# The gated stage of a convolution kernel: the third sum and the projected sums copied out of PSUM by ScalarE instead of VectorE

## The chip, the cores and the metric

The kernel runs on one core of one Trainium2 chip. The metric is the device time of one execution in microseconds (us). Engines are named as in the profile: PE (TensorE), DVE (VectorE), ACT (ScalarE), POOL (GpSimd) and SP (SyncE, which here only issues DMAs).

## The reference, cut to what matters

The program has four layers on a tensor of 4 images x 48 channels x 256 x 256. The change touches only the last one, a gated feed-forward with a patch-wise Fourier filter:

```python
h = jnp.einsum('bchw,oc->bohw', x, w_in)                 # 48 -> 192 channels
h = conv(h, w_dw, 3x3, 'SAME', groups=192)               # depthwise
x1, x2 = jnp.split(h, 2, axis=1)
h = jax.nn.gelu(x1, approximate=False) * x2
y = jnp.einsum('bchw,oc->bohw', h, w_out)                # 96 -> 48 channels
...                                                      # 8x8 patches, rfft2, * fft_w, irfft2
x = x + y                                                # layer input is group-normalised
```

## The kernel before, in words

`gated_phase` computes everything up to and including the product with `w_out`; `filter_phase` after it does the patch filter. The two linear steps in front of the gate are folded into one set of weights, so that a row pair of `h` comes from matmuls over normalised input rows. Two rows of output share work: the kernel computes **four sums** m[0] to m[3] and forms m[0]+(m[1]+m[2]) and (m[1]-m[2])-m[3].

The work goes in 4 batches (images) of 32 **strips** of 8 rows. A strip has two **halves** (h = 2u and 2u+1; j = 0 and 1), a half has three **tiles** in the order 2, 0, 1 (x_c, x_a, x_b). A tile is 24 matmuls into its own two PSUM banks `four[tile]`.

Each engine has its own in-order queue, with semaphores between them.

- PE (lines 1245 to 1261): for each half three tiles, each waiting until DVE has emptied that tile's banks (`taken`). After the even half of strip u it runs `project(b, u - 1)`: 32 short matmuls with `w_out` into `px_sum[0]` and `px_sum[1]`, which wait for `gated` of both halves of strip u-1. So the gate of an odd half must be done by the time that PE has gone through the next (even) half.
- DVE (lines 1306 to 1341): for each tile five instructions: copy of m[2] to `second` (1315), `both` = m[1] + and - second (1317, 1318), then two sums into the output rows (1322, 1323). After the third tile four products make the gate (1336, 1337, 1336, 1337), whose two inputs both lie in SBUF. In even halves two copies move the projected sums out of PSUM into `stage` (`move`, 1295).
- ACT (lines 1266 to 1283): for each half two Gelu (1269 on x_c, 1271 on x_a), each after DVE has finished that tile. After those of an odd half it runs `rs.prepare` for the strip two further on: for even strips `norm` first (lines 695 to 707: normalise 16 new rows), then, after POOL's sums are there, a rounding copy of them (727, "own high").
- POOL (lines 739 to 759): per strip four instructions that form sums of rows (754), and, after ACT's rounding copy, one long subtraction that makes the low part (758, "own low"). All read two SBUF operands.
- SP: per strip the DMAs that shift "own" to "next", every second strip a load of raw rows, every fourth a store of `stage`, which waits for `moved`.

Each batch ends with `project` and `move` of its last strip, the stores, and only then the shifting DMAs of the next batch's first strip, since SP's queue is in order.

Of the kernel before, what the change touches and what calls it, by code (L numbers as in the profile page):

```python
# [21 lines left out]
ALU = mybir.AluOpType  # L22
# [571 lines left out]
NSTRIP = H // STRIP  # L594
SLOTS = 2
# [4 lines left out]
class RowStream:  # L600
# [111 lines left out]

    def prepare(self, act, b, u):

        if u == 0:
            self.norm(act, b, 0)
        if u % 2 == 0:
            self.norm(act, b, u // 2 + 1)
        if self.plain:
            self.wait_rows(act, b, u)  # L720
            rows = self.block[u // 2 % 2][:, STRIP * (u % 2):STRIP * (u % 2) + self.rows, :]
        else:
            self.ph.hold(act, self.summed, AHEAD + NSTRIP * b + u + 1)
            rows = self.sums4[:, :, :]

        self.ph.hold(act, self.conved, self.per * (NSTRIP * b + u + 1))
        self.nc.scalar.copy(self.parts["own", "high"][u % SLOTS][:, :, :], rows).then_inc(self.rounded, 1)  # L727
# [441 lines left out]
def gated_phase(nc, p, src, scale, shift, mixed):  # L1169
# [6 lines left out]
    with Phase(nc, "gf") as ph:  # L1176
        NH = 2 * NSTRIP
        NC = 2 * C
        G = W // 32
        TILES = (2, 0, 1)  # L1180
        HN = 2 * PAIRS
        rs = RowStream(nc, ph, src, scale, shift, 2 * len(TILES))
        four = [[ph.ps(f"four{t}{j}") for j in range(2)] for t in range(3)]
        px_sum = [ph.ps(f"px_sum{j}") for j in range(2)]
        second = ph.sb("second", [128, HN])
        both = ph.sb("both", [128, 2, HN])
        x_a = [ph.sb(f"x_a{k}", [128, 2, HN]) for k in range(2)]
        x_b = ph.sb("x_b", [128, 2, HN])
# [4 lines left out]
        w_out = ph.sb("w_out", [128, 2, NC])  # L1193
        stage = [ph.sb(f"stage{k}", [128, NC, G * QS]) for k in range(2)]
        taken, gelued, gated, mid = ph.sem("taken"), ph.sem("gelued"), ph.sem("gated"), ph.sem("mid")
        projected, moved = ph.sem("projected"), ph.sem("moved")
        w_in, zeroed = ph.sem("w_in"), ph.sem("zeroed")
        stored = [ph.sem(f"stored{k}") for k in range(2)]
# [4 lines left out]
        @block.sync  # L1203
        def _(sp):
            sp.dma_start(w_out[:, :, :], p["w_out"]).then_inc(w_in, 16)
            def store(b, q):
                ph.hold(sp, moved, 2 + 2 * NSTRIP * b + 2 * QS * (q + 1))
                sp.dma_start(mixed[:, :, bass.ds(QB * b + q, 1), :].rearrange("p m q n -> p m (q n)"),
                             stage[q % 2][:, :, :]).then_inc(stored[q % 2], 16)

            def before_load(b, hb):
                rs.wait_normed(sp, b, hb)
                if hb >= 4 and hb % 2 == 0:
                    store(b, hb // 2 - 2)

            def last_stores(b):
                store(b, QB - 2)
                store(b, QB - 1)

            rs.sync(sp, before_load, last_stores)  # L1220
            for k in range(2):
                sp.wait_ge(stored[k], 16 + 16 * QB * B // 2)
# [40 lines left out]
        @block.scalar  # L1263
        def _(act):
            act.wait_ge(rs.cleared, 1)
            def batch(b, last):
                for h in range(NH):
                    act.wait_ge(taken, 3 + 3 * NH * b + 3 * h + 1)
                    nc.scalar.activation(gelu_c[h % 2][64:128, :, :], x_c[h % 2][0:64, :, :], ACT.Gelu).then_inc(gelued, 1)
                    act.wait_ge(taken, 3 + 3 * NH * b + 3 * h + 2)  # L1270
                    nc.scalar.activation(x_a[h % 2][:, :, :], x_a[h % 2][:, :, :], ACT.Gelu).then_inc(gelued, 1)
                    if h % 2 == 1:
                        u = h // 2 + SLOTS
                        if u < NSTRIP:
                            rs.prepare(act, b, u)
                        elif not last:
                            rs.prepare(act, b + 1, u - NSTRIP)

            for u in range(SLOTS):
                rs.prepare(act, 0, u)  # L1280
            with act.Fori(0, B - 1) as b:
                batch(b, False)
            batch(B - 1, True)

        @block.vector
        def _(dve):
            def move(b, s):

                q, sq = s // QS, s % QS
                if sq == 0:  # L1290
                    dve.wait_ge(stored[q % 2], 16 * (QB // 2 * b + q // 2 + 1))
                out = stage[q % 2][:, :, :].rearrange("p m (g s) -> p g m s", s=QS)
                for j in range(2):
                    dve.wait_ge(projected, 4 + 2 * NSTRIP * b + 2 * s + j + 1)
                    nc.vector.tensor_copy(out[:, 4 * j:4 * j + 4, :, sq],
                                          px_sum[j][:, 0:4 * NC].rearrange("p (g m) -> p g m", g=4)).then_inc(moved, 1)

            for k in range(2):
                nc.vector.memset(hid_c[k][0:64, :, :], 0.0).then_inc(zeroed, 1)
            dve.sem_inc(taken, 3)  # L1300
            dve.sem_inc(gated, 2)
            dve.sem_inc(projected, 4)
            dve.sem_inc(moved, 2)
            for k in range(2):
                dve.sem_inc(stored[k], 16)
            with dve.Fori(0, B) as b:
                for h in range(NH):
                    k, u, j = h % 2, h // 2, h % 2
                    for n, tile in enumerate(TILES):
                        out = {0: x_a[k], 1: x_b, 2: x_c[k]}[tile]  # L1310
                        v = 3 * NH * b + 3 * h + n
                        m = [four[tile][t // 2][:, (t % 2) * HN:(t % 2 + 1) * HN] for t in range(4)]
                        rs.wait_conved(dve, b, 3 * h + n)
                        dve.wait_ge(taken, 3 + v)
                        nc.vector.tensor_copy(second[:, :], m[2]).then_inc(mid, 1)
                        dve.wait_ge(mid, 2 * v + 1)
                        nc.vector.tensor_tensor(both[:, 0, :], m[1], second[:, :], ALU.add)
                        nc.vector.tensor_tensor(both[:, 1, :], m[1], second[:, :], ALU.subtract).then_inc(mid, 1)
                        dve.wait_ge(mid, 2 * v + 2)

                        dve.wait_ge(gated, NH * b + h + (2 if tile == 1 else 1))
                        nc.vector.tensor_tensor(out[:, 0, :], both[:, 0, :], m[0], ALU.add)
                        nc.vector.tensor_tensor(out[:, 1, :], both[:, 1, :], m[3], ALU.subtract).then_inc(taken, 1)
                    dve.wait_ge(projected, 2 * NSTRIP * b + 2 * u + 2)

                    def hid(t, lo, hp):
                        w = t[u % 2][lo:128, :, :].rearrange("p g (w h x) -> p (g w) h x", w=2, h=2)[:, :, hp]
                        return w.rearrange("p a (i j) -> p i a j", j=HALF)[:, 2 * j:2 * j + 2]

                    def px(t, lo, hp):  # L1330
                        return t[lo:128, hp, :].rearrange("p (i a j) -> p i a j", i=2, j=HALF)

                    dve.wait_ge(gelued, 2 * NH * b + 2 * h + 2)
                    dve.wait_ge(taken, 3 + 3 * NH * b + 3 * h + 3)
                    for hp in range(2):
                        nc.vector.tensor_tensor(hid(hid_c, 64, hp), px(gelu_c[k], 64, hp), px(x_c[k], 64, hp), ALU.mult)
                        last = nc.vector.tensor_tensor(hid(hid_a, 0, hp), px(x_a[k], 0, hp), px(x_b, 0, hp), ALU.mult)
                    last.then_inc(gated, 1)
                    if j == 0 and u:
                        move(b, u - 1)  # L1340
                move(b, NSTRIP - 1)


QS = 4
QB = NSTRIP // QS
# [152 lines left out]
def build(nc, p, out):  # L1498
# [5 lines left out]
    with Phase(nc, "all") as ph:  # L1504
# [28 lines left out]
        with Phase(nc, "l3") as l3:  # L1533
            p["w_hid"] = [l3.sb(f"w_hid_{q}", [C2, 2, 4, 4 * C2], F32R) for q in ("high", "low")]
            kernels_phase(nc, p, ("x1", "x2"))
            gated_phase(nc, p, dram["x3"], scale, shift, mixed)
# [91 lines left out]
```

## Time and profile before

| what | value |
|---|---|
| median of 3 runs | 13144.71 us (13124.85 to 13150.98) |
| span of the profiled execution | 13144.2 us |
| gated stage in it | about 9780 to 12710 us |
| PE busy over the span | 11157.8 us (85%) |
| DVE busy over the span | 8880.5 us (68%) |
| ACT busy over the span | 2972.7 us (23%) |
| POOL busy over the span | 5287.2 us (40%) |

Busy time is the time in which an engine has an instruction of its own in work, waits for a port inside an instruction included. An instruction's start and duration in the timeline are in us; "idle before" is the time that its engine had nothing in work, with the instruction that ended it.

### The profile page before, as it was taken

To read this page: it belongs to the slowest core of one execution; us is meant where nothing else is said; L and a number is where in the kernel's file an instruction comes from. 1 tells how busy PE (TensorE), PEld (TensorE's weight loads), DVE (VectorE), ACT (ScalarE), POOL (GpSimd) and SP (SyncE) were. 2 spreads that over 40 slices of the span, in tenths; PEclk is the share of its full clock that TensorE was granted. 3 is DMA by queue.
4 is the path that set the end of the run, shared out by engine and by line. 5 is a ranking of instruction groups with operands and counts; after the bars stand their busy time and mean duration, and the time that the engine had idled before them with its cause. 6 is when DMAs were issued, how large, how long until landed. Compare 5 with 4: busy or idle time off the path is not lost. (4 is left out here: it accounts for less than half of the span.)

```text
span 13144.2 us, 246996 instructions
## 1 busy us (share of the span) xinstructions
PE 11157.8 (85%) x81544; PEld 10207.3 (78%) x81544; DVE 8880.5 (68%) x21283; ACT 2972.7 (23%) x3144; POOL 5287.2 (40%) x5685
## 2 busy tenths in 40 slices
PE   0999998999898989877598989966649999898989
PEld 0999998666698977666598977756549999898974
DVE  5444443222487989865597879955549989898974
ACT  0222222222212200033211210034432222222210
POOL 0666664333344433344344433333334444343420
PEclk9999998999999999988799999977769999999999
DMA  9666665999765656588765656579975555454559
GB/s 171 135 136 135 138 138 107 194 195 193 155 173 148 180 135 134 119 163 156 138 172 145 171 143 134 129 146 187 187 135 107 99 110 111 98 112 94 116 166 360
DMA packets 1975011, 1959.91 MB, mean 149 GB/s; under 512 B 1222908, under 2 KB 1862948, under 8 KB 1900324
## 3 DMA queue, kind: packets, MB, share of 16 engines
q1 hardware_dynamic: 1873700, 1847.67, 61.7%
q0 software_dynamic: 100352, 100.67, 5.7%
q8 instruction: 453, 7.42, 0.2%
q14 instruction: 506, 4.15, 0.1%
HBM read 806.96 MB, written 604.77 MB: 107 GB/s over the span
## 5 line engine op out<-in xcount | busy, mean ns | idle before, releaser
L568 ACT COPY lt_out<-lt_state 96x512 f32<-96x512 f32 x512 | 616.6, 1204 | 2817.6 <-DVE lt_state L270 2817.3
L758 POOL TENSOR_TENSOR gf_own_low<-gf_sums,gf_own_high 96x2080 fp32r<-96x2080 f32 x128 | 609.9, 4765 | 1539.5 <-ACT gf_own_high L727 1539.5
L238 PE MATMUL lt_sum<-lt_high,lt_w_high 96*96 96x256 f32 (+1 forms) x3072 | 608.1, 311 | 653.6 <-DVE lt_high L269 594.5
L295 POOL TENSOR_TENSOR lt_low<-lt_state,lt_high 96x256 fp32r<-96x256 f32 (+1 forms) x1024 | 673.9, 666 | 1155.9 <-DVE lt_state L270 1154.2
L238 PEld LDWEIGHTS lt_sum<-lt_high,lt_w_high 96*96 96x96 f32 (+1 forms) x3072 | 468.9, 185 | 672.0 <-DVE lt_high L269 610.9
L1254 PE MATMUL gf_four<-gf_own_high,l_w_hid_high 96*128 96x256 f32 x3072 | 883.7, 288 | 108.6 <-DMA gf_next_low<-gf_own_low 108.6
L295 POOL TENSOR_TENSOR rt_low<-rt_out,rt_high 96x128 fp32r<-96x128 f32 x1024 | 529.8, 517 | 993.1 <-DVE rt_out L270 993.1
L1254 PE MATMUL gf_four<-gf_next_high,l_w_hid_low 96*128 96x256 f32 x3072 | 874.0, 285 | 0.0
L1254 PE MATMUL gf_four<-gf_next_low,l_w_hid_high 96*128 96x256 f32 x3072 | 873.0, 284 | 0.0
L1254 PE MATMUL gf_four<-gf_own_low,l_w_hid_high 96*128 96x256 f32 x3072 | 873.0, 284 | 0.0
L1254 PE MATMUL gf_four<-gf_own_high,l_w_hid_low 96*128 96x256 f32 x3072 | 871.8, 284 | 0.0
L1254 PE MATMUL gf_four<-gf_next_high,l_w_hid_high 96*128 96x256 f32 x3072 | 871.6, 284 | 0.0
L758 POOL TENSOR_TENSOR qk_own_low<-qk_sums,qk_own_high 96x2080 fp32r<-96x2080 f32 x128 | 596.9, 4663 | 669.4 <-ACT qk_own_high L727 669.4
L973 DVE COPY qk_second<-qk_four 128x192 f32<-128x192 f32 x512 | 183.1, 358 | 1010.0 <-PE qk_four L946 1010.0
L295 POOL TENSOR_TENSOR dn_low<-dn_out,dn_high 96x128 fp32r<-96x128 f32 x1024 | 530.0, 518 | 697.5 <-DVE dn_out L270 697.5
L295 POOL TENSOR_TENSOR up_low<-up_state,up_high 96x128 fp32r<-96x128 f32 x1024 | 530.2, 518 | 642.1 <-DVE up_state L270 642.1
L269 DVE TENSOR_TENSOR lt_high<-lt_sum,lt_in 96x256 fp32r<-96x256 f32 x1024 | 424.1, 414 | 527.6 <-DMA lt_in<-right 280.2
L1159 DVE TENSOR_TENSOR va_raw<-va_sum,va_raw 96x512 f32<-96x512 f32 x256 | 175.9, 687 | 838.1 <-PE va_sum L1131 838.1
L238 PE MATMUL rt_sum<-rt_low,rt_w_high 96*96 96x256 f32 (+1 forms) x3072 | 619.8, 311 | 105.5 <-POOL rt_low L295 8.4
L758 POOL TENSOR_TENSOR va_own_low<-va_block,va_own_high 96x1300 fp32r<-96x1300 f32 x128 | 383.0, 2992 | 799.3 <-ACT va_own_high L727 799.3
L754 POOL TENSOR_TENSOR gf_sums<-gf_block 96x520 f32<-96x520 f32 x512 | 651.3, 1300 | 82.2 <-ACT gf_block L707 60.0
L269 DVE TENSOR_TENSOR rt_high<-rt_sum,rt_in 96x256 fp32r<-96x256 f32 x1024 | 635.4, 620 | 69.5 <-DMA rt_in<-up 35.0
(225 smaller groups left out, 36195.1 us busy)
## 6 DMA issues: line engine op xcount, KB each, us to landing
qk_next_high<-qk_own_high SPq DMA_DIRECT2D x256, 389.8 KB, 5.2
qk_next_low<-qk_own_low SPq DMA_DIRECT2D x256, 389.8 KB, 5.2
gf_next_high<-gf_own_high SPq DMA_DIRECT2D x256, 389.8 KB, 5.4
gf_next_low<-gf_own_low SPq DMA_DIRECT2D x256, 389.8 KB, 5.5
dn_in<-x SPq DMA_DIRECT2D x32, 3072.0 KB
down<-dn_out SPq DMA_DIRECT2D x32, 3072.0 KB, 14.2
up_in<-down SPq DMA_DIRECT2D x32, 3072.0 KB
up<-up_out SPq DMA_DIRECT2D x32, 3072.0 KB
```

Source lines behind the costliest of these rows:

```text
L238: mm = self.nc.tensor.matmul(self.sums[c][r % 2][0:C2, 0:2 * PAIRS], w[0:kk, s, :], s_[0:kk, prev, 2 * c:2 * c + 2, s:s + PAIRS], start=(n ...
L269: self.nc.vector.tensor_tensor(high, total, row_in, ALU.add).then_inc(self.rounded[c], 1)
L295: self.nc.gpsimd.tensor_tensor(self.low[0:C2, r % RING, 2 * c:2 * c + nb, 1:1 + PAIRS], state[:, 0:nb], self.high[0:C2, r % RING, 2 * c:2 ...
L568: nc.scalar.copy(step_view(outs[k][:, :], axis, BLK - 1 - r, 0, B), row).then_inc(placed, 1)
L754: last = g.tensor_tensor(self.sums4[:, 4 * t:4 * t + 4, :], d[x], d[y], op)
L758: g.tensor_tensor(self.parts["own", "low"][u % SLOTS][:, :, :], rows, self.parts["own", "high"][u % SLOTS][:, :, :], ALU.subtract).then_in ...
L973: nc.vector.tensor_copy(second[:, 0, :], m[2]).then_inc(mid, 1)
L1159: nc.vector.tensor_tensor(v, sums[g % 4][0:C2, :].rearrange("p (i k j) -> p i k j", i=4, j=HALF), v, ALU.add).then_inc(added, 1)
L1254: mm = nc.tensor.matmul(four[tile][t // 2][:, (t % 2) * HN:(t % 2 + 1) * HN], w[:, ab, t, 128 * tile:128 * tile + 128], px[:, 4 * t + 2 * ...
```

## The change

A tile's m[2] is copied to `second` by ACT (a new function `lift`, signalled by `lifted`), with two buffers instead of one; DVE waits for it and starts with the two `both` instructions. `mid` now counts DVE's second `both` instruction and frees a `second` buffer. `move` goes from DVE's queue to ACT's. `prepare` is split into `prepare_rows` (the `norm` part) and `prepare_high` (wait for POOL's sums, rounding copy). In a half ACT's queue is: lift of tile 0, in odd halves `prepare_rows`, lift of tile 1, Gelu of x_c, lift of tile 2, Gelu of x_a, in odd halves `prepare_high`, in even halves `move` of the strip before. The other phases that use `prepare` run the same instructions as before.

```diff
     def prepare(self, act, b, u):
+        self.prepare_rows(act, b, u)
+        self.prepare_high(act, b, u)
+
+    def prepare_rows(self, act, b, u):
         if u == 0:
             self.norm(act, b, 0)
         if u % 2 == 0:
             self.norm(act, b, u // 2 + 1)
+
+    def prepare_high(self, act, b, u):
         if self.plain:
...
-        second = ph.sb("second", [128, HN])
+        second = [ph.sb(f"second{k}", [128, HN]) for k in range(2)]
...
+        lifted = ph.sem("lifted")
...
+            def lift(b, h, n):
+                v = 3 * NH * b + 3 * h + n
+                rs.wait_conved(act, b, 3 * h + n)
+                act.wait_ge(mid, v + 1)
+                nc.scalar.copy(second[(3 * h + n) % 2][:, :], four[TILES[n]][1][:, 0:HN]).then_inc(lifted, 1)
+
+            def move(b, s):
+                q, sq = s // QS, s % QS
+                if sq == 0:
+                    act.wait_ge(stored[q % 2], 16 * (QB // 2 * b + q // 2 + 1))
+                out = stage[q % 2][:, :, :].rearrange("p m (g s) -> p g m s", s=QS)
+                for j in range(2):
+                    act.wait_ge(projected, 4 + 2 * NSTRIP * b + 2 * s + j + 1)
+                    nc.scalar.copy(out[:, 4 * j:4 * j + 4, :, sq],
+                                   px_sum[j][:, 0:4 * NC].rearrange("p (g m) -> p g m", g=4)).then_inc(moved, 1)
+
             def batch(b, last):
                 for h in range(NH):
+                    u, j = h // 2 + SLOTS, h % 2
+                    at = (b, u) if u < NSTRIP else (b + 1, u - NSTRIP)
+                    more = j == 1 and not (last and u >= NSTRIP)
+                    lift(b, h, 0)
+                    if more:
+                        rs.prepare_rows(act, *at)
+                    lift(b, h, 1)
                     act.wait_ge(taken, 3 + 3 * NH * b + 3 * h + 1)
                     nc.scalar.activation(gelu_c[h % 2][64:128, :, :], x_c[h % 2][0:64, :, :], ACT.Gelu).then_inc(gelued, 1)
+                    lift(b, h, 2)
                     act.wait_ge(taken, 3 + 3 * NH * b + 3 * h + 2)
                     nc.scalar.activation(x_a[h % 2][:, :, :], x_a[h % 2][:, :, :], ACT.Gelu).then_inc(gelued, 1)
-                    if h % 2 == 1:
-                        u = h // 2 + SLOTS
-                        if u < NSTRIP:
-                            rs.prepare(act, b, u)
-                        elif not last:
-                            rs.prepare(act, b + 1, u - NSTRIP)
+                    if more:
+                        rs.prepare_high(act, *at)
+                    if j == 0 and h:
+                        move(b, h // 2 - 1)
+                move(b, NSTRIP - 1)
...
-            def move(b, s):
...
+            dve.sem_inc(mid, 2)
...
-                        rs.wait_conved(dve, b, 3 * h + n)
+                        third = second[(3 * h + n) % 2]
+                        dve.wait_ge(lifted, v + 1)
                         dve.wait_ge(taken, 3 + v)
-                        nc.vector.tensor_copy(second[:, :], m[2]).then_inc(mid, 1)
-                        dve.wait_ge(mid, 2 * v + 1)
-                        nc.vector.tensor_tensor(both[:, 0, :], m[1], second[:, :], ALU.add)
-                        nc.vector.tensor_tensor(both[:, 1, :], m[1], second[:, :], ALU.subtract).then_inc(mid, 1)
-                        dve.wait_ge(mid, 2 * v + 2)
+                        nc.vector.tensor_tensor(both[:, 0, :], m[1], third[:, :], ALU.add)
+                        nc.vector.tensor_tensor(both[:, 1, :], m[1], third[:, :], ALU.subtract).then_inc(mid, 1)
+                        dve.wait_ge(mid, 2 + v + 1)
...
-                    if j == 0 and u:
-                        move(b, u - 1)
-                move(b, NSTRIP - 1)
```

## Rows read from the trace of the kernel before

**Rows 1.** Windows, 200 us mid-stage: us, then PE, PEld, DVE, ACT, POOL, PEclk, DMA
```profile
10600.00:10800.00 200.00, 196.11 (x1642) 195.29 (x1641) 187.72 (x372) 55.87 (x67) 92.76 (x46) 1.00 0.52 105
```

**Rows 2.** Waits in the stage, PE then DVE: us in total, times, longest
```profile
PE gf_px_sum L1239 <- DVE gf_hid_a L1337: 117.0, 68, 14.6
...
DVE gf_second L1315 <- PE gf_four L1254: 130.8, 23, 32.3
```

**Rows 3.** Groups by line: busy us, mean ns of one, idle before
```profile
L1336 DVE TENSOR_TENSOR gf_hid_c<-gf_gelu_c,gf_x_c 64x256 f32<-64x256 f32 x512 | 571.7, 1117 | 17.9 <-ACT gf_x_a L1271 5.8
L1337 DVE TENSOR_TENSOR gf_hid_a<-gf_x_a,gf_x_b 128x256 f32<-128x256 f32 x512 | 389.5, 761 | 6.9
L1315 DVE COPY gf_second<-gf_four 128x256 f32<-128x256 f32 x768 | 322.7, 420 | 147.6 <-PE gf_four L1254 130.8
...
L1295 DVE COPY gf_stage<-gf_px_sum 128x384 f32<-128x384 f32 x256 | 199.9, 858 | 20.4 <-PE gf_px_sum L1240 20.4
...
L727 ACT CAST gf_own_high<-gf_sums 96x2080 fp32r<-96x2080 f32 x128 | 246.2, 1923 | 19.2 <-POOL gf_sums L754 19.2
L1271 ACT ACTIVATE gf_x_a<-gf_x_a 128x512 f32<-128x512 f32 x256 | 161.7, 632 | 389.0 <-DVE gf_x_a L1323 388.9
...
L701 ACT ACTIVATE gf_block<-gf_raw,all_shift,all_scale 96x1024 f32<-96x1024 f32 x128 | 152.0, 1235 | 35.4 <-DMA gf_raw<-x 35.4
...
L705 ACT COPY gf_block<-gf_block 96x130 f32<-96x130 f32 x60 | 16.8, 280 | 0.0
```

**Rows 4.** Timeline, DVE at an odd half: start us, us, instruction
```profile
10103.52 0.42 DVE L1317 TENSOR_TENSOR gf_both<-gf_four,gf_second 128x256 f32<-128x256 f32 x1
...
10105.64 0.43 DVE L1337 TENSOR_TENSOR gf_hid_a<-gf_x_a,gf_x_b 128x256 f32<-128x256 f32 x1
10106.08 4.80 DVE L1336 TENSOR_TENSOR gf_hid_c<-gf_gelu_c,gf_x_c 64x256 f32<-64x256 f32 x1
10110.89 1.46 DVE L1337 TENSOR_TENSOR gf_hid_a<-gf_x_a,gf_x_b 128x256 f32<-128x256 f32 x1
```

**Rows 5.** Timeline, ACT and POOL at the same odd half
```profile
10103.06 0.63 ACT L1271 ACTIVATE gf_x_a<-gf_x_a 128x512 f32<-128x512 f32 x1 [1.51 <-DVE gf_x_a L1323]
10103.60 1.92 ACT L727 CAST gf_own_high<-gf_sums 96x2080 fp32r<-96x2080 f32 x1
...
10105.70 4.89 POOL L758 TENSOR_TENSOR gf_own_low<-gf_sums,gf_own_high 96x2080 fp32r<-96x2080 f32 x1 [7.06 <-ACT gf_own_high L727]
...
10110.77 1.29 POOL L754 TENSOR_TENSOR gf_sums<-gf_block 96x520 f32<-96x520 f32 x1 [0.18 <-POOL gf_own_low L758]
```

**Rows 6.** Timeline, POOL one and two strips later, and DVE's gate of the first
```profile
10131.47 4.65 POOL L758 TENSOR_TENSOR gf_own_low<-gf_sums,gf_own_high 96x2080 fp32r<-96x2080 f32 x1 [15.87 <-ACT gf_own_high L727]
...
10136.62 1.43 DVE L1337 TENSOR_TENSOR gf_hid_a<-gf_x_a,gf_x_b 128x256 f32<-128x256 f32 x1
...
10148.78 4.90 POOL L758 TENSOR_TENSOR gf_own_low<-gf_sums,gf_own_high 96x2080 fp32r<-96x2080 f32 x1 [7.07 <-ACT gf_own_high L727]
```

**Rows 7.** Timeline, PE: end of an even half, projections of two strips
```profile
10111.11 0.28 PE L1254 MATMUL gf_four<-gf_own_low,l_w_hid_high 96*128 96x256 f32 x1
10111.23 0.28 PE L1254 MATMUL gf_four<-gf_next_low,l_w_hid_high 96*128 96x256 f32 x1
10112.48 0.46 PE L1239 MATMUL gf_px_sum<-gf_w_out,gf_hid_a 128*128 128x96 f32 x2 [0.96 <-DVE gf_hid_a L1337]
...
10133.54 0.36 PE L1239 MATMUL gf_px_sum<-gf_w_out,gf_hid_a 128*128 128x96 f32 x2
```

**Rows 8.** Timeline at the end of the first batch: ACT, DVE, PE
```profile
10484.30 0.63 ACT L1269 ACTIVATE gf_gelu_c<-gf_x_c 64x512 f32<-64x512 f32 x1
10484.96 0.63 ACT L1271 ACTIVATE gf_x_a<-gf_x_a 128x512 f32<-128x512 f32 x1
...
10485.72 3.69 DVE L1336 TENSOR_TENSOR gf_hid_c<-gf_gelu_c,gf_x_c 64x256 f32<-64x256 f32 x1 [1.94 <-ACT gf_x_a L1271]
...
10508.15 0.73 PE L1239 MATMUL gf_px_sum<-gf_w_out,gf_hid_a 128*128 128x96 f32 x2 [14.57 <-DVE gf_hid_a L1337]
```

More of the change, by code:

```diff
@@ L1286, in _ @@
         def _(dve):
-            def move(b, s):
[L1289 to L1296, printed above, removed]
             for k in range(2):
```

## The prediction

> **What bounds the kernel now.** I first read the windows in the middle of the stage, then the waits of PE and DVE, and only then the timeline, because the busy shares alone mislead here. In 200 us PE is busy for 196.1 and DVE for 187.7, so both look like the bound; ACT has 55.9 [rows 1]. The waits decide: in the whole stage DVE waits for PE's tiles only 23 times and 130.8 us, in spells of up to 32 us (those lie between batches), while PE waits 68 times, 117 us, for the gate (line 1337) in front of its projections [rows 2]. So DVE never rests between batches, and PE rests a little: DVE bounds, PE is close behind.
>
> How close? POOL's long subtraction comes once a strip; every second one starts 10148.78 - 10105.70 = 43.08 us apart [rows 5, 6], so a strip takes **21.54 us**. PE alone: the projections at 10112.48 waited, the next at 10133.54 did not [rows 7], which makes **21.06 us** for a strip of PE work. What DVE work holds back is therefore 0.48 us a strip, however much is taken off DVE.
>
> The second thing to see is what DVE's time is made of. A product of the gate takes 0.43 us by itself [rows 4], but 1.12 and 0.76 on average [rows 3]: (0.69 + 0.33) x 512 = 522 us, about 4 us a strip, are waits inside the instruction. The timeline shows for what. The third product starts 0.38 us after POOL's long subtraction and ends 0.29 after it (10105.70 + 4.89 = 10110.59; 10110.88). The fourth starts 0.12 after POOL's next instruction and ends 0.29 after that one [rows 4, 5]. The product that starts 0.06 *before* POOL's (10105.64) runs in its 0.43, and POOL's then takes 4.89 instead of 4.65 [rows 4 to 6]. So whoever comes first keeps the other out. Such a blocked gate is what PE's projections wait for (0.96 us) [rows 7]. In the strips between, ACT normalises rows before its rounding copy, POOL starts later, and the gate falls into the short instructions: 1.43 for a product [rows 6], and PE does not wait.
>
> **The change part by part.** *Off DVE:* a strip loses six copies of 0.42 and two of 0.86 [rows 3]: 2.5 + 1.7 = 4.2 us. DVE's need falls to some 17.4 us against PE's 21.06, so from now on DVE follows PE tile by tile, and ends a tile soon after PE does.
>
> *On ACT:* the same eight copies. A copy of 256 columns: from 2080 and 512 columns ACT has (1.923 - 0.632) / 1568 = 0.82 ns a column, so 0.632 - 256 x 0.00082 = 0.42 us; no row shows ACT reading so much PSUM, so the bounds are the 0.28 of 130 columns and the 0.63 of 512 [rows 3]. I take 0.42, the interpolation. The moves cost 0.5 to 0.9 (PSUM, scattered writes), hidden: their `projected` comes about 3 us ahead of the next tile. ACT goes from 28% to under 50%; nothing here waits for its throughput. The load on SP is unchanged; its stores now wait for ACT's moves instead of DVE's.
>
> *New waits.* `lift` waits for PE; behind it in ACT's queue stand the Gelu, the rounding copy and thus POOL and SP's shifting DMAs. `prepare_rows` between lifts 0 and 1 takes at most 0.48 + 2 x 1.235 + 0.28, say 3.2 us [rows 3] (the first term is a short activation that I put at 0.48), against 24 x 0.12 = 2.88 us that PE needs for tile 1 [rows 7]: lift 1 is up to 0.75 late, and DVE's 1.7 us for that tile still end before tile 2. No cost. `prepare_rows` runs earlier than before, none of its DMAs is issued by it, and raw rows are loaded a strip ahead.
>
> *The order that decides.* Let 0 be the end of PE's third tile of an odd half. The lift starts 0.13 later (the delay from ACT's Gelu, 10485.59, to DVE's product, 10485.72 [rows 8]; bounds 0 and the 0.18 from ACT to POOL [rows 5]) and ends at 0.55.
> - ACT, POOL: the Gelu starts 0.03 behind it (10484.93 to 10484.96) [rows 8], and POOL's long subtraction 2.64 behind the Gelu's start (10103.06 to 10105.70) [rows 5]: **3.22**.
> - DVE: `both` starts 0.13 behind the lift; from there to the third product it is 10106.08 - 10103.52 = 2.56 [rows 4]: **3.24**.
>
> So in *every* odd half, no longer in every second strip, POOL starts 0.02 us ahead of the third product. It blocks it until 3.22 + 4.65 + 0.29 = 8.16; POOL's next instruction, at 7.87 + 0.18 = 8.05, lasts 1.29 [rows 5] and blocks the fourth until 9.34 + 0.29 = 9.63; PE hears of it at 9.76 (0.13, as from 10112.35 to 10112.48). PE has the next even half done at 72 x 0.12 = 8.64 and could start the projections at 8.48 (0.12 after the last matmul's start, which lasts 0.28) [rows 7]. It waits **1.28 us in every strip**: period 21.06 + 1.28 = 22.34, that is +0.80. Does DVE catch up? From 9.63 three tiles of 1.68 and a free gate end by 16.5, POOL's short ones by about 13.3; the next odd half's first tile comes at 22.34 - 5.76 = 16.6. So the pattern repeats.
>
> Read beside it: the Trainium skill, page "SBUF — State Buffer", sections "SBUF: two separate sides" and "Who interferes with whom", says that a DVE instruction with two SBUF inputs and a GpSimd instruction that reads SBUF share a port pair, that the one that starts first keeps it for its whole length, and that the other blocks fully. By that rule the third product, 0.02 behind, is blocked, which speaks against this change; the trace agrees at 0.38 and 0.12 behind and 0.06 ahead [rows 4, 5], and no row lies between.
>
> *Sum.* Projections 0 to 29 of a batch wait for such a gate: 30 x 4 = 120 strips x 0.80 = +96. At the end of three batches PE now waits 14.57 us for the last gate [rows 8], since DVE has fallen behind; it becomes 9.76: 3 x -4.8 = -14. There the first rows of the next batch (two normalisations, about 5.5 us) stand between lifts 0 and 1, which makes the projections of strip 30 some 0.5 later each: +2. Stores and shifting DMAs behind that stay. 96 - 14 + 2 = +84. On the profiled execution, whose span of 13144.2 is the median (13144.71) within 0.5: **13228 us**. With the bounds of the lift (-0.14, +0.21) and of its signal (-0.13, +0.05), times 120, this case spans 13196 to 13259.
>
> **The rivals.** *A, the third product slips in.* 0.02 us is less than I can read, and what counts is the moment at which each engine asks for the port, not the start of its row. Then the product ends at 3.67, POOL is held up by 0.32 (by 0.24 where the product ended 0.37 behind its start [rows 4 to 6]; here 0.45) and ends at 8.19, the fourth product at 8.48, PE hears at 8.61: a wait of 0.13. Period 21.19, 120 x -0.35 = -42, batch ends 3 x -6.0 + 2 = -16: **13086**. The side is decided by 0.02 us: it holds if POOL asks for its port later, behind its start, than DVE does.
>
> *B, no collision.* If POOL's subtraction starts 0.45 or more later than worked out, all four products (done at 4.11) are through. PE never waits: 120 x -0.5 = -60, batch ends 3 x -10.3 = -31: **13053**. Against it: both chains hang on the same lift, so a slower lift moves both. The Trainium skill, page "Perfetto Trace Analysis", section "Optimizing Scalar/DVE Operations", says that with DVE saturated it may make sense to offload work to Scalar. Taken alone that rule leads to this case; the trace agrees that DVE is saturated [rows 1, 2], but the gate's waits are not work that can be offloaded.
>
> *C, ACT's order costs more.* A lift stuck behind a rounding copy that waits for POOL's sums would hold up DVE and PE's banks. POOL needs 4.9 + 4 x 1.3, some 10 us of 22, so the sums are there 10 us early; each 0.25 us a strip would still be 30 us: over **13270**.
>
> **How the numbers follow.** Forecast 0.60, A 0.20, B 0.08, C 0.07, a mixture of the forecast and A that ends within 0.2% of before 0.05. 0.2% (26 us) is about what a measurement of this kernel can tell from no change. Faster: A and B, 0.28, less a little for A's upper edge, 0.27; same 0.06; slower 0.67. The range, 13068 to 13270, holds the forecast's own 13196 to 13259, A and the mixture: 0.85, and leaves out B and C.
>
> **What would show it.** Right: POOL's long subtractions evenly spaced at about 22.3 us; PE's wait for line 1337 in nearly all projections, about 1.1 us each, some 120 to 160 us in all; DVE's busy share down but the mean of line 1336 up, one product of 4.7 to 4.9 us in every strip; DVE waiting for lifts. Wrong: a spacing near 21.2 with the fourth product blocked instead of the third (A), or products of 0.43 throughout (B); a lift far from 0.42; PE waiting for `taken` (C).

## The result and the profile after

The changed kernel takes 13189.53 us (median; 13171.61 to 13204.09) against 13144.71 us: a ratio of **1.0035, 95% interval 1.0025 to 1.0045**. It is slower by 45 us; the forecast was 13228 us, +84 us on the profiled execution. Its profiled span is 13202.4 us, 58.2 us more than before. That execution (13204.09 us) was the slowest of the nine of the changed kernel, while the span of before, 13144.2, lies at the median of its runs; the change costs some 45 us, not 58.

First the page's busy times and, for the gated stage, the waits (engine, line, what it waited for: us in total, times, longest us). In this kernel line 1280 is the lift, 1340 the first `both`, 1359 and 1360 the gate's products, 1263 a tile's matmuls, 1248 the first line of `project`, 735 the rounding copy, 766 POOL's long subtraction.

```profile
PE 11192.7 (85%) x81544; PEld 10227.1 (77%) x81544; DVE 8537.8 (65%) x20259; ACT 3433.8 (26%) x4171; POOL 5250.1 (40%) x5685
...
ACT gf_second L1280 <- PE gf_four L1263: 972.1, 570, 27.7
DVE gf_both L1340 <- ACT gf_second L1280: 595.6, 391, 36.9
PE gf_px_sum L1248 <- DVE gf_hid_a L1360: 148.2, 123, 9.4
```

Against [rows 2] the roles are swapped: DVE now waits 391 times for a lift (and the lifts 570 times for PE's tiles), and PE waits for the gate in 123 projections instead of 68. The groups by line of DVE and ACT (xcount, then busy us and mean ns of one) and the windows of the same 200 us as [rows 1]:

```profile
L1359 DVE TENSOR_TENSOR gf_hid_c<-gf_gelu_c,gf_x_c 64x256 f32<-64x256 f32 x512 | 738.1, 1442 | 12.2
L1360 DVE TENSOR_TENSOR gf_hid_a<-gf_x_a,gf_x_b 128x256 f32<-128x256 f32 x512 | 375.2, 733 | 6.9
L1280 ACT COPY gf_second<-gf_four 128x256 f32<-128x256 f32 x768 | 285.6, 372 | 976.1 <-PE gf_four L1263 972.1
L1290 ACT COPY gf_stage<-gf_px_sum 128x384 f32<-128x384 f32 x256 | 201.2, 883 | 58.1 <-PE gf_px_sum L1249 58.1
...
10600.00:10800.00 200.00, 191.80 (x1595) 189.97 (x1594) 161.04 (x290) 85.37 (x137) 86.62 (x47) 1.00 0.47 98
```

DVE fell from 187.7 to 161.0 busy, and PE fell too, from 196.1 to 191.8. DVE lost work and PE became idler; the mean of the gate's first line rose from 1117 to 1442 ns against [rows 3]. Where the blocked product stands shows in the timeline of an odd half (start, duration, engine, line, operation; in brackets the idle time before it):

```profile
10107.71 0.37 ACT L1280 COPY gf_second<-gf_four 128x256 f32<-128x256 f32 x1 [1.87 <-PE gf_four L1263]
10107.98 0.63 ACT L1306 ACTIVATE gf_x_a<-gf_x_a 128x512 f32<-128x512 f32 x1
10108.51 1.92 ACT L735 CAST gf_own_high<-gf_sums 96x2080 fp32r<-96x2080 f32 x1
...
10108.21 0.42 DVE L1340 TENSOR_TENSOR gf_both<-gf_four,gf_second 128x256 f32<-128x256 f32 x1 [1.26 <-ACT gf_second L1280]
...
10110.32 0.43 DVE L1360 TENSOR_TENSOR gf_hid_a<-gf_x_a,gf_x_b 128x256 f32<-128x256 f32 x1
10110.76 4.80 DVE L1359 TENSOR_TENSOR gf_hid_c<-gf_gelu_c,gf_x_c 64x256 f32<-64x256 f32 x1
10115.58 1.46 DVE L1360 TENSOR_TENSOR gf_hid_a<-gf_x_a,gf_x_b 128x256 f32<-128x256 f32 x1
...
10110.61 4.68 POOL L766 TENSOR_TENSOR gf_own_low<-gf_sums,gf_own_high 96x2080 fp32r<-96x2080 f32 x1 [12.38 <-ACT gf_own_high L735]
10132.83 4.90 POOL L766 TENSOR_TENSOR gf_own_low<-gf_sums,gf_own_high 96x2080 fp32r<-96x2080 f32 x1 [12.52 <-ACT gf_own_high L735]
...
10115.97 0.28 PE L1263 MATMUL gf_four<-gf_next_low,l_w_hid_high 96*128 96x256 f32 x1
10117.17 0.46 PE L1248 MATMUL gf_px_sum<-gf_w_out,gf_hid_a 128*128 128x96 f32 x2 [0.93 <-DVE gf_hid_a L1360]
```

One lift at 10107.71 releases both chains. ACT's Gelu and rounding copy release POOL at 10110.61; DVE's six instructions (two `both`, two sums, two products) bring the third product to 10110.76. It is 0.15 us late and takes 4.80 instead of 0.43, ending 0.27 after POOL does; the fourth takes 1.46. PE hears of it at 10117.17, after 0.93 us idle. In a plain strip of the first three batches POOL's subtraction starts 22.10 us after the previous one (before: 21.54 on average), and the third product starts 0.14 to 0.16 behind POOL in 115 of 128 strips.

**Where the 58 us lie.** From the last long subtraction ahead of one batch's end to that ahead of the next, the trace before has 11235.42 - 10501.48 = 733.94 us and this one 11265.40 - 10514.74 = 750.66: +16.7. Of that 32 x 0.56 = +17.9 is the strips' period, +2.9 is one disturbed strip, of which below, and the remaining -4.1 belongs to the strips around the batch's end. From the first long subtraction to the last it is +65.8 over the four batches; the stage starts 3.3 us earlier, and what follows its last long subtraction is 4.3 shorter: 65.8 - 3.3 - 4.3 = 58.2.

**The disturbed strips.** One strip in each batch takes 24.9 to 26.6 us, and the last batch has a second one of 23.25. In four of these five the sum that makes x_b starts 0.34 us later than usual, behind DVE's own `both`; in the last batch's 24.9 the first `both` of that tile itself is 0.37 late. The second product so starts behind POOL's subtraction as well, as here in the first batch:

```profile
10177.24 4.68 POOL L766 TENSOR_TENSOR gf_own_low<-gf_sums,gf_own_high 96x2080 fp32r<-96x2080 f32 x1 [12.42 <-ACT gf_own_high L735]
...
10176.08 0.42 DVE L1345 TENSOR_TENSOR gf_x_b<-gf_both,gf_four 128x256 f32<-128x256 f32 x1 [0.48 <-DVE gf_both L1341]
...
10177.31 4.89 DVE L1360 TENSOR_TENSOR gf_hid_a<-gf_x_a,gf_x_b 128x256 f32<-128x256 f32 x1
...
10185.05 0.66 PE L1248 MATMUL gf_px_sum<-gf_w_out,gf_hid_a 128*128 128x96 f32 x2 [2.14 <-DVE gf_hid_a L1360]
```

It is 0.07 us behind, three products are blocked, and PE waits 2.14 us. The windows around the end of that wait (us; busy time of PE, PEld, DVE, ACT, POOL; granted clock; DMA share; GB/s):

```profile
10183.00:10185.00 2.00, 0.00 (x0) 0.00 (x0) 1.99 (x3) 0.00 (x0) 2.00 (x3) 1.00 1.12 195
10185.00:10187.00 2.00, 1.95 (x10) 1.96 (x10) 1.83 (x6) 0.51 (x1) 2.00 (x2) 0.54 0.72 192
10187.00:10189.00 2.00, 2.00 (x11) 2.00 (x11) 1.76 (x5) 1.33 (x4) 0.13 (x1) 0.50 1.14 196
```

PE comes back at a granted clock of 0.54 and 0.50, the level of 1.2 GHz, and from the first projection to the next tile it takes 6.8 us instead of 3.6. The last batch has two waits of 2.06 us: behind the one at 12391.87 the clock fell to 0.50, behind the one at 12438.80 it stayed at 1.00, and that strip is the one of 23.25. The five disturbed strips cost 4.5 + 3 x 2.9 + 1.2 = 14 us, which the forecast did not have.

### The profile page after: what moved, and what is told of

It reads as the page before. It is cut to its first block and busy times, and to the rows that moved or that the text cites. A ratio compares the mean times of both kernels' runs of the same rounds, so it can differ in the third digit from the quotient of the medians.

```text
span 13202.4 us, 247512 instructions
## 1 busy us (share of the span) xinstructions
PE 11192.7 (85%) x81544; PEld 10227.1 (77%) x81544; DVE 8537.8 (65%) x20259; ACT 3433.8 (26%) x4171; POOL 5250.1 (40%) x5685
## 5 line engine op out<-in xcount | busy, mean ns | idle before, releaser
L1359 DVE TENSOR_TENSOR gf_hid_c<-gf_gelu_c,gf_x_c 64x256 f32<-64x256 f32 x512 | 738.1, 1442 | 12.2
L1340 DVE TENSOR_TENSOR gf_both<-gf_four,gf_second 128x256 f32<-128x256 f32 x768 | 324.7, 423 | 604.1 <-ACT gf_second L1280 595.6
```

The costliest lines, as they stand in the source:

```text
L1340: nc.vector.tensor_tensor(both[:, 0, :], m[1], third[:, :], ALU.add)
```

## The experiments

The theories carry letters in the expectations. **T**, the forecast's: POOL's long subtraction starts just ahead of a gate product, blocks it, and PE waits for the gate. **H**: the hand-over through ACT costs, since DVE waits for each lift. **M**: the moves on ACT cost. **D**: DVE's own work is the bound, so that taking copies off it is what gains, and blocked products come second. **O**, in experiment 5: ACT's order alone decides, so that a later rounding copy gains without the copies on ACT too. Ratios are to the kernel before, on the same chip.

**1. Only the rounding copy moved later.** In the changed kernel the rounding copy, which releases POOL, goes behind the first lift of the next even half, past the odd half's gate.

```diff
                     lift(b, h, 0)
+                    if late:
+                        rs.prepare_high(act, *late)
+                        late = None
...
                     if more:
-                        rs.prepare_high(act, *at)
+                        late = at
+                        if h == NH - 1:
+                            rs.prepare_high(act, *late)
```

> The changed kernel, with ACT's rounding copy of an odd half moved behind the first lift of the next even half (at the end of a batch it stays). POOL's subtraction then starts about 5.4 us after PE's third tile, behind the gate's fourth product (done at about 4.0). Theory T (the collision of POOL's subtraction with the gate makes PE wait): products of 0.43, no wait of PE for line 1337 between batches, a strip at 20.95 to 21.1 us instead of 22.10, 13055 to 13090 us. Rival H (the hand-over of each tile from PE to ACT to DVE, 596 us of DVE waiting for lifts, delays the gates): the hand-over is the same, so the time stays at 13175 to 13205.

13046.98 us, ratio 0.9935 (0.9917 to 0.9953): 143 us less than the changed kernel by the medians, and 1.0% less by the two ratios, each to its own runs of the kernel before, though each copy is still on ACT. The trace's odd half, its windows and its waits:

```profile
10114.75 0.42 DVE L1365 TENSOR_TENSOR gf_hid_c<-gf_gelu_c,gf_x_c 64x256 f32<-64x256 f32 x1
10115.18 0.43 DVE L1366 TENSOR_TENSOR gf_hid_a<-gf_x_a,gf_x_b 128x256 f32<-128x256 f32 x1
...
10116.70 4.65 POOL L766 TENSOR_TENSOR gf_own_low<-gf_sums,gf_own_high 96x2080 fp32r<-96x2080 f32 x1 [10.87 <-ACT gf_own_high L735]
...
10600.00:10800.00 200.00, 200.00 (x1684) 200.00 (x1684) 148.20 (x304) 90.82 (x143) 95.02 (x50) 1.00 0.57 114
...
DVE gf_both L1346 <- ACT gf_second L1280: 735.0, 514, 36.4
PE gf_px_sum L1248 <- DVE gf_hid_a L1366: 38.0, 7, 9.4
```

The gate is through 1.1 us before POOL starts; PE is busy without a gap, and a strip takes 20.93 us. DVE waits *more* for lifts than in the changed kernel (735.0 against 595.6 us) while the kernel is faster: T holds, H falls. The even half's gate now meets POOL's short instructions (its products take 0.90 to 1.43) and nobody waits for that, since its projections come a whole half later.

**2. POOL's long subtraction cut short, in the changed kernel.** In the gated stage only 1 of 16 rows of the low part is formed; the other 15 are left out and stay at the zeros that are written once at the start.

```diff
...
-            g.tensor_tensor(self.parts["own", "low"][u % SLOTS][:, :, :], rows,
-                            self.parts["own", "high"][u % SLOTS][:, :, :], ALU.subtract).then_inc(self.rest, 1)
+            n = low or self.rows
+            g.tensor_tensor(self.parts["own", "low"][u % SLOTS][:, 0:n, :], rows[:, 0:n, :],
+                            self.parts["own", "high"][u % SLOTS][:, 0:n, :], ALU.subtract).then_inc(self.rest, 1)
...
-                rs.pool_batch(pool, b)
+                rs.pool_batch(pool, b, low=1)
```

> The changed kernel, with POOL's long subtraction in the gated stage done for one row of 16 only (the low parts of the other rows stay zero, that part of the computation is left out): 0.4 us instead of 4.67. T: the third product is blocked for 0.5 instead of 4.8 us, the gate is done about 5 us after PE's third tile, PE doesn't wait, a strip at about 21.0 us, 13035 to 13080 us. H: POOL's length plays no part, 13175 to 13205.

13024.23 us, 0.9919 (0.9902 to 0.9935), a little below the expected band, with the third product still 0.15 us behind POOL in most strips:

```profile
10591.12 0.46 POOL L769 TENSOR_TENSOR gf_own_low<-gf_sums,gf_own_high 96x130 fp32r<-96x130 f32 x1 [15.40 <-ACT gf_own_high L735]
...
10591.27 0.60 DVE L1362 TENSOR_TENSOR gf_hid_c<-gf_gelu_c,gf_x_c 64x256 f32<-64x256 f32 x1
...
PE gf_px_sum L1251 <- DVE gf_hid_a L1363: 20.1, 4, 5.3
```

PE waits for the gate at the four batch ends alone, and a strip takes 20.93 us. What costs in the changed kernel is the length of that one POOL instruction.

**3. The same cut in the kernel before.** The edit is that of experiment 2, with the same part left out; the copies stay on DVE.

> The kernel before, with the same short subtraction (15 of 16 rows of the low parts left out). T: DVE's 21.5 us a strip held about 4 us of port waits, 2 of them from the long subtraction; without them DVE needs less than PE's 21.06 and PE bounds: 13040 to 13090 us, the copies staying on DVE. Rival D (DVE's instructions themselves bound the kernel before, so that work had to be taken off it): 13130 to 13150.

13029.56 us, 0.9923 (0.9906 to 0.9940). Without the long subtraction the kernel before ends within 5 us of the changed one, copies on DVE or not: D falls. (Each comes from its own start: the kernel before gains 0.8% by this cut, the changed one 1.2%.) DVE now waits for PE's tiles 328 times, before 23 times [rows 2]: DVE bounded the kernel before only by its time in blocked products, and 4.2 us of copies a strip fit beside PE. The waits, and a timeline that answers how near a start may be:

```profile
DVE gf_second L1318 <- PE gf_four L1257: 359.9, 328, 32.0
...
10046.32 0.46 POOL L761 TENSOR_TENSOR gf_own_low<-gf_sums,gf_own_high 96x130 fp32r<-96x130 f32 x1 [12.68 <-ACT gf_own_high L727]
...
10046.35 0.71 DVE L1339 TENSOR_TENSOR gf_hid_c<-gf_gelu_c,gf_x_c 64x256 f32<-64x256 f32 x1
```

A product 0.03 us behind a POOL instruction of 0.46 ends 0.28 behind that one's end. The forecast's two chains were 0.02 apart by its working, and rival A rested on their order being unreadable at that distance; at 0.03 the later one is already blocked.

**4. The moves back on DVE, in the changed kernel.**

```diff
-                    if j == 0 and h:
-                        move(b, h // 2 - 1)
-                move(b, NSTRIP - 1)
...
         def _(dve):
+            def move(b, s):
...
+                    if j == 0 and u:
+                        move(b, u - 1)
+                move(b, NSTRIP - 1)
```

> The changed kernel with the moves of the projected sums back on DVE, only the lifts on ACT. T: the moves come behind the gate of an even half, for which nothing waits; the collision is that of the changed kernel: a strip at 22.1 us, 13175 to 13205 us. Rival M (ACT's moves hold up its lifts and so DVE): the loss goes, 13130 us or less.

13181.17 us, 1.0036 (1.0022 to 1.0050): the same as the changed kernel, period 22.10. M falls; in the changed kernel it doesn't matter where the moves run.

**5. The rounding copy moved later, in the kernel before.** It goes behind the Gelu of x_c of the next even half; the copies stay on DVE.

```diff
                     nc.scalar.activation(gelu_c[h % 2][64:128, :, :], x_c[h % 2][0:64, :, :], ACT.Gelu).then_inc(gelued, 1)
+                    if late:
+                        rs.prepare_high(act, *late)
+                        late = None
...
-                            rs.prepare(act, b, u)
...
+                            late = (b, u) if u < NSTRIP else (b + 1, u - NSTRIP)
+                            rs.prepare_rows(act, *late)
+                            if h == NH - 1:
+                                rs.prepare_high(act, *late)
```

> The kernel before, copies on DVE, with ACT's rounding copy moved behind the Gelu of x_c of the next even half, the analogue of what made the changed kernel faster. T: POOL's subtraction then starts 2.6 us behind that Gelu, in front of the even half's gate, whatever DVE's pace; its four products wait for the long and three short instructions, 6.8 us instead of 1.75, and DVE needs some 22.7 us a strip: 13230 to 13330 us, slower than before, though the gate that PE waits for is free. Rival O (to have POOL start behind the odd half's gate is enough, on whichever engine the copies are): 13050 to 13100.

13312.60 us, 1.0125 (1.0106 to 1.0144), in T's band, though a strip takes 23.17 us instead of the expected 22.7: O falls, and "later" by itself is no cure. DVE runs later in the kernel before, and this place puts the subtraction on the even half's gate:

```profile
10102.89 4.64 POOL L766 TENSOR_TENSOR gf_own_low<-gf_sums,gf_own_high 96x2080 fp32r<-96x2080 f32 x1 [13.12 <-ACT gf_own_high L735]
...
10104.42 3.40 DVE L1349 TENSOR_TENSOR gf_hid_c<-gf_gelu_c,gf_x_c 64x256 f32<-64x256 f32 x1
10107.83 1.47 DVE L1350 TENSOR_TENSOR gf_hid_a<-gf_x_a,gf_x_b 128x256 f32<-128x256 f32 x1
...
10115.24 0.58 PE L1262 MATMUL gf_four<-gf_own_high,l_w_hid_high 96*128 96x256 f32 x1 [1.93 <-DVE gf_x_c L1336]
...
10116.00:10120.00 4.00, 4.00 (x21) 4.00 (x20) 3.61 (x11) 0.63 (x1) 0.00 (x0) 0.50 0.24 40
```

The gate takes 7.4 us; DVE, which has all copies, comes late to the next tile, and PE waits for the banks (`taken`, 1.93 us) instead of for the gate. Here too the clock after the wait is 0.50. Only this one later place was tried in the kernel before.

**6. Only the moves on ACT, in the kernel before.**

```diff
         def _(act):
+            def move(b, s):
...
+                    elif h:
+                        move(b, h // 2 - 1)
+                move(b, NSTRIP - 1)
...
-                    if j == 0 and u:
-                        move(b, u - 1)
-                move(b, NSTRIP - 1)
```

> The kernel before with only the moves on ACT; the copies of the third sum stay on DVE. D (DVE's work bounds, so any of it taken off helps): DVE needs 1.4 us a strip less, PE bounds, 13060 to 13110 us. T: DVE then follows PE closely, and in every second strip POOL's subtraction starts about 2.25 us behind PE's third tile, at the first product instead of the third: the gate is done at 9.9 to 11.2, PE waits 1.3 to 2.7 us there, and a wait of over 2 us may halve its clock for the projections (3.5 us more, as in one strip of the changed kernel): 13140 to 13450 us, not faster than before.

13391.01 us, 1.0186 (1.0166 to 1.0205). Less work on DVE, and over 240 us more: D is refuted a second time. POOL's long subtractions now come 18.31 and 29.48 us apart by turns, 47.8 for a pair of strips instead of 43.08. In every second one the *first* product is late:

```profile
10129.38 4.67 POOL L758 TENSOR_TENSOR gf_own_low<-gf_sums,gf_own_high 96x2080 fp32r<-96x2080 f32 x1 [8.14 <-ACT gf_own_high L727]
...
10129.42 4.92 DVE L1339 TENSOR_TENSOR gf_hid_c<-gf_gelu_c,gf_x_c 64x256 f32<-64x256 f32 x1
...
10138.43 0.74 PE L1239 MATMUL gf_px_sum<-gf_w_out,gf_hid_a 128*128 128x96 f32 x2 [2.63 <-DVE gf_hid_a L1340]
...
10140.00:10142.00 2.00, 2.00 (x12) 2.00 (x10) 1.79 (x5) 0.63 (x1) 0.00 (x0) 0.50 0.02 4
```

By 0.04 us all four products are blocked; PE waits 2.63 us, and the granted clock behind the wait is 0.50.

**7. The rounding copy earlier, in the changed kernel.** It goes ahead of the odd half's third lift, so that POOL is sure to start before the gate.

```diff
+                    if more:
+                        rs.prepare_high(act, *at)
                     lift(b, h, 2)
...
-                    if more:
-                        rs.prepare_high(act, *at)
```

> The changed kernel with ACT's rounding copy ahead of the third lift of an odd half instead of behind the Gelu. T: POOL starts at 2.25 instead of 3.03 us, the third lift is 1.9 us later, all four products are blocked, the gate is done at 11.2 instead of 9.5 us, PE's wait grows from 0.9 to 2.65 us a strip: 13380 to 13430 us if its clock stays up, 13750 to 13850 if the clock falls to half in each such wait, as it did in one of 2.14 us in the changed kernel. Rival (the collision costs the same wherever it falls): 13175 to 13205.

13648.64 us, 1.0385 (1.0367 to 1.0404): all four products are blocked, and PE waits 351.7 us for the gate, 123 times. The direction is T's; the size lies between its two cases, with the clock up and with it falling in each wait. The projections' first matmul in three strips:

```profile
9972.57 0.46 PE L1248 MATMUL gf_px_sum<-gf_w_out,gf_hid_a 128*128 128x96 f32 x2 [2.62 <-DVE gf_hid_a L1360]
9996.38 0.74 PE L1248 MATMUL gf_px_sum<-gf_w_out,gf_hid_a 128*128 128x96 f32 x2 [2.66 <-DVE gf_hid_a L1360]
...
10126.14 0.74 PE L1248 MATMUL gf_px_sum<-gf_w_out,gf_hid_a 128*128 128x96 f32 x2 [2.62 <-DVE gf_hid_a L1360]
```

The waits are alike. After the first the granted clock stays at 1.00 and the strip takes 23.8 us; after the other two it is 0.50 for some us and the strip takes 26.5.

**8. Experiment 1, and at the end of a batch too.** The last rounding copy of a batch goes behind the last moves; the edit is shown against experiment 1.

```diff
-                        if h == NH - 1:
-                            rs.prepare_high(act, *late)
...
                 move(b, NSTRIP - 1)
+                if late:
+                    rs.prepare_high(act, *late)
```

> As the run with the rounding copy behind the next half's first lift, and at the end of a batch, where it had stayed, behind the last moves. T: the last gate of three batches is free as well, PE waits 4.2 instead of 9.4 us there: 13047 - 3 x 5.2 = 13031, and 10 us less if PE's clock then stays up: 13005 to 13040 us. If the next batch's second strip comes late by it: 13047 or more.

13031.18 us, 0.9911 (0.9892 to 0.9930), the fastest kernel here that computes everything. Its waits:

```profile
PE gf_px_sum L1248 <- DVE gf_hid_a L1366: 22.1, 7, 4.2
```

At three batch ends the longest wait fell from 9.4 to 4.2 us: 3 x 5.2 = 15.6, and against experiment 1 the total fell by 15.9. That the medians differ by 15.8 as well is no proof of the sum: the two ran on different chips, and the intervals of their ratios overlap. So the change as made loses 45 us, and with one ACT instruction placed elsewhere it gains about 115.

## Why the forecast was right, and which terms were off

**The bound and the mechanism were right.** PE takes over as the bound, the gate of every odd half is hit at its third product, PE waits in nearly every strip, and the sign follows. Experiments 1 and 2 take the collision away by two independent edits and both end at 20.93 us a strip; H, M, D and O each fell to a run. Rivals A (the third product slips in) and B (no collision) did not occur; B's time, 13053, lies near experiment 1 (13046.98), but by luck: there a strip of PE is 0.13 us shorter than B had it (120 x 0.13 = 16 us less), while the batch ends kept their 9.4 us (3 x 5.2 = 16 us more). Where the batch ends are free too, in experiment 8, it is 116 us below the kernel before on its chip, against the 91 of B. Rival C did not occur either.

**What was luck.** The forecast had POOL ahead of the third product by 0.02 us, and its working was wrong by 0.13 at the Gelu (below). The error happened to put POOL further ahead; the same error the other way would have let the third product in first, which is rival A, at 13086 us and with the other sign.

**The terms.** Zero is put 0.13 us ahead of the lift, as in the forecast, at 10107.58 (the last matmul of PE's third tile ends at 10107.60). Forecast against trace:
- lift: 0.42, measured 0.37, inside the bounds. The 0.13 from its end to `both` is as forecast, and the third product is at 3.18 (forecast 3.24).
- Gelu: forecast to start 0.03 *behind* the lift's end; it starts 0.10 *ahead* of it (10107.98 against 10108.08). This step failed. It was read from the Gelu of x_c followed by that of x_a [rows 8], and took that gap for one between any two ACT instructions. In the changed kernel, too, a Gelu of x_c starts 0.02 to 0.03 behind the lift (130 times), but the Gelu of x_a starts about 0.10 ahead of the lift's end (127 of 130 times). That ACT's rows can overlap stood in [rows 5], where the rounding copy starts at 10103.60 and the Gelu ends at 10103.69.
- POOL: forecast at 3.22, measured at 3.03. So the forecast's margin of 0.02, the reason for rival A's 0.20, was in truth 0.15.
- gate done at 9.46 and heard at 9.59 (forecast 9.63 and 9.76).
- period: forecast 21.06 + 1.28 = 22.34. PE's own strip is 20.93 (experiment 1), and a strip of 22.10 leaves 1.17 for the wait (PE's idle time in the row is 0.93). So 0.13 of the difference of 0.24 was in PE's strip, which was worked out from two projections of which one had waited [rows 7], and 0.11 in the wait.

With the strip's excess at 0.56 instead of 0.80, 120 strips give +67 instead of +96. The batch ends gave the forecast's sign: PE's longest wait went from 14.57 [rows 8] to 9.4 (forecast 9.76). Not forecast were the five disturbed strips, +14 us, which hid half of that error. The step mis-sized most is thus the strip's excess, by 29 us.

**The signs named ahead.** Even spacing of the long subtractions: yes, at 22.10 (forecast 22.3). PE's wait in nearly all projections, 120 to 160 us in all: 148.2, 123 times. DVE's share down, and one product of 4.7 to 4.9 us in every strip: yes, in nearly all; the third product's line has its mean at 1442 ns instead of 1117. DVE waiting for lifts: yes, and harmless.

**What stays open.** What makes DVE pause in the disturbed strips was not tried. The same pause of 0.48 us, usually 0.14, stands ahead of line 1345 twelve times in the trace, three times a batch and some 91 to 94 us apart; only where it falls on the third tile of an odd half does it meet POOL. An 8 KB transfer of the profile's instruction queue starts 0.66 to 0.94 us after each of the twelve, but that it belongs to the pause is not shown. Open too is whether the copies on ACT are needed at all: a place for the rounding copy that spares both gates of the kernel before was not looked for beyond experiment 5, and without the long subtraction that kernel takes 13029.56 us, about as long as experiment 8 (13031.18).

## What to carry to other kernels

A busy engine's time may be another's: before moving work off it, compare an instruction's mean with its shortest time, and look for what the other engine of the port has in work while it is long. In this kernel the longest POOL instruction with SBUF operands was the one to place against DVE's products of two SBUF operands: the place of its release was worth 1.2% (experiment 8 against the change), and the eight copies a strip hardly anything by themselves (experiments 2 and 3 end 5 us apart). Where two chains hang on one signal, as the lift here, an error of 0.1 us in either can decide the order, so release the long instruction by something that can't come before the short ones.

## What the runs showed of the hardware

**The port decision is sharp.** Products 0.03, 0.04, 0.07 and 0.15 us behind POOL's start were blocked for its whole length, in instructions of 0.46 and of 4.7 us alike, and end about 0.28 after it; before the change one 0.06 ahead went through [rows 4, 5]. Nearer still the start of the row no longer tells: in experiment 6, products that start level with a short POOL instruction or up to 0.01 us ahead of it went through in some strips (0.42 us) and were blocked in others (1.38 us). The Trainium skill, page "SBUF — State Buffer", section "Who interferes with whom", says that whoever issues first gets the shared ports for the whole instruction and that the other fully blocks. By the starts of the rows the traces agree down to 0.03 us.

**PE's clock was halved after some waits.** After the waits of 1.93, 2.14 and 2.63 us shown above the granted clock was 0.50 (1.2 GHz), and a pair of projection matmuls right behind the last two took 0.66 and 0.74 us instead of 0.46; after the changed kernel's waits of 0.93 us it stayed at 1.00 (2.4 GHz) over 200 us. The length of the wait doesn't decide alone: in experiment 7 waits of 2.62 us left the clock at 1.00 in one strip and at 0.50 in another, the two waits of 2.06 us of the changed kernel's last batch differ in the same way, and the kernel before has four waits of 2.18 us behind which it stays at 1.00. What else decides is not settled here.

**Some ACT instructions overlap.** The Gelu of x_a starts 0.10 us before the lift ahead of it has ended, the rounding copy 0.10 before that Gelu's end (10108.51 against 10108.61): such a chain is shorter than the sum of its durations. The Gelu of x_c does not overlap: it starts 0.02 to 0.03 behind the lift ahead of it, and a lift as much behind it. What makes the difference was not tried.
